# One-hot lanes of the destination side: compared by edge, turned by TensorE and copied by ScalarE, in place of id rows broadcast to all partitions

### Which function is being tuned?

```python
row, col = (edge_index[0], edge_index[1])
d_raw = (edge_weight / CUTOFF)[:, None]
edge_input = jnp.concatenate([x[row], x[col], edge_attr, d_raw], axis=-1)
h = jax.nn.silu(edge_input @ ew1 + eb1)
m_ij = jax.nn.silu(h @ ew2 + eb2)
agg = jax.ops.segment_sum(m_ij, row, num_segments=x.shape[0])
```

### What was edited?

The one-hot matrix is built with edges on partitions: a small operation takes each edge's lane in its tile (`dst_lane`, from the `dst` in the record), a compare with the row of lane numbers gives `dst_hot` in bf16, four transposes of TensorE turn it into PSUM, and a ScalarE copy writes `own_hot` in fp32. The broadcast load of the ids and SyncE's wait for its reader are dropped.

```diff
@@ -44,7 +44,7 @@
 CODE = 16
 CODE_WORDS = CODE // 2
 SLOTS = 8
-MAX_STEPS, LOGIT_STEPS, SLOT_STEPS, OWN_STEPS = 10, 4, 6, 5
+MAX_STEPS, LOGIT_STEPS, SLOT_STEPS, OWN_STEPS = 10, 4, 7, 5
 NO_GROUP = GROUPS + 1
 Z_SPARE = (NO_GROUP + 1) * GE
 Z_ROWS = Z_SPARE + SLOTS * GE
@@ -288,7 +288,8 @@
 
         at = 0
         xr, at = carve(at, [4, U, REC])
-        rows, at = carve(at, [4, U, P], I32)
+        dst_hot, at = carve(at, [4, U, P], BF16)
+        dst_lane, at = carve(at, [4, U])
         own_hot, at = carve(at, [4, U, P])
         x_t, at = carve(at, [4, GE])
         slot_in, at = carve(at, [4, U], I32)
@@ -425,14 +426,10 @@
                 if g.back(4).exists():
                     sp.wait_ge(S("x_transposed"), g.back(4).done())
                     sp.sem_inc(S("sp_go"), 1)
-                    sp.wait_ge(S("own_hot_ready"), g.back(4).done())
-                    sp.sem_inc(S("sp_go"), 1)
                     sp.wait_ge(S("slot_step"), g.back(4).done(SLOT_STEPS))
                     sp.sem_inc(S("sp_go"), 1)
                 for u in range(U):
                     sp.dma_start(xr[:, r, u, :], rec_d[bass.ds(firsts[u], P), :]).then_inc(S(f"rec_in{r}"), 16)
-                    sp.dma_start(rows[:, r, u], ids_d[1:2, bass.ds(firsts[u], P)].broadcast_to([P, P])
-                                 ).then_inc(S(f"rec_in{r}"), 16)
                     sp.dma_start(slot_in[:, r, u:u + 1], pos_d[bass.ds(firsts[u], P), :]).then_inc(S(f"rec_in{r}"), 16)
 
             edge_pipeline(sp, SUPER, 0, load_chunks)
@@ -703,6 +700,8 @@
                     if g.back(4).exists():
                         act.wait_ge(S("z_done"), g.back(4).done())
                     act.activation(x_t[0:KX, g.slot(4), :], ps[g.slot(2)][0:KX, :], ACT.Copy).then_inc(S("x_t_ready"), 1)
+                    act.activation(own_hot[:, g.slot(4)].rearrange("p u f -> p (u f)"), ps[4 + g.slot(2)][:, 0:GE // 2].bitcast(BF16), ACT.Copy
+                                   ).then_inc(S("x_t_ready"), 1)
 
             act.wait_ge(S("x_t_clear"), 1)
             edge_pipeline(act, SUPER, 4, bring)
@@ -873,8 +872,7 @@
                 if g is not None:
                     r = g.slot(2)
                     tiles = four(mybir.EngineType.PE, chunk_tile, g, NT - 1)
-                    pe.wait_ge(S("x_t_ready"), g.done())
-                    pe.wait_ge(S("own_hot_ready"), g.done())
+                    pe.wait_ge(S("x_t_ready"), g.done(2))
                     if g.back(2).exists():
                         pe.wait_ge(S("z_ready"), g.back(2).done())
                     for u in range(U):
@@ -888,9 +886,12 @@
                 g = of(1)
                 if g is not None:
                     r = g.slot(4)
-                    pe.wait_ge(S(f"rec_in{r}"), g.uses(4, 16 * 3 * U))
+                    pe.wait_ge(S(f"rec_in{r}"), g.uses(4, 16 * 2 * U))
                     if g.back(2).exists():
-                        pe.wait_ge(S("x_t_ready"), g.back(2).done())
+                        pe.wait_ge(S("x_t_ready"), g.back(2).done(2))
+                    pe.wait_ge(S("dst_hot_ready"), g.done())
+                    for u in range(U):
+                        pe.transpose(ps[4 + g.slot(2)][:, 0:GE // 2].bitcast(BF16)[:, u * P:(u + 1) * P], dst_hot[:, r, u, :], ident_b)
                     for u in range(U):
                         mm = pe.transpose(ps[g.slot(2)][0:KX, u * P:(u + 1) * P], xr[:, r, u, 0:KX], ident)
                     mm.then_inc(S("x_transposed"), 1)
@@ -1240,7 +1241,7 @@
                 def after(k):
                     dve.wait_ge(small, g.back(1).done(SLOT_STEPS) + k)
 
-                dve.wait_ge(S(f"rec_in{r}"), g.uses(4, 16 * 3 * U))
+                dve.wait_ge(S(f"rec_in{r}"), g.uses(4, 16 * 2 * U))
                 src_col = xr[:, r, :, REC - 2:REC - 1].bitcast(I32).rearrange("p u a -> p (u a)")
                 dst_col = xr[:, r, :, REC - 1:REC].bitcast(I32).rearrange("p u a -> p (u a)")
                 if g.back(1).exists():
@@ -1249,18 +1250,20 @@
                                          ).then_inc(small, 1)
                 dve.tensor_tensor(to_spare, spare[:, g.slot(SLOTS) * U:(g.slot(SLOTS) + 1) * U], slot_in[:, r], ALU.subtract).then_inc(small, 1)
                 dve.tensor_scalar(lane_i[:, r], src_col, P - 1, None, ALU.bitwise_and).then_inc(small, 1)
+                dve.scalar_tensor_tensor(dst_lane[:, r], dst_col, lane_col, lane_node[:, bass.ds(g.at * U, U)], ALU.add, ALU.subtract
+                                         ).then_inc(small, 1)
                 if g.back(4).exists():
-                    dve.wait_ge(S("z_done"), g.back(4).done())
-                dve.tensor_tensor(own_hot[:, r], rows[:, r],
-                                  lane_node[:, bass.ds(g.at * U, U)].unsqueeze(2).broadcast_to([P, U, P]), ALU.is_equal
-                                  ).then_inc(S("own_hot_ready"), 1)
+                    dve.wait_ge(S("x_transposed"), g.back(4).done())
+                after(4)
+                dve.tensor_tensor(dst_hot[:, r], lanes.unsqueeze(1).broadcast_to([P, U, P]),
+                                  dst_lane[:, r].unsqueeze(2).broadcast_to([P, U, P]), ALU.is_equal).then_inc(S("dst_hot_ready"), 1)
                 after(2)
                 dve.tensor_tensor(to_spare, to_spare, beyond, ALU.mult).then_inc(small, 1)
                 if g.back(SLOTS).exists():
                     dve.wait_ge(S(f"z_put{g.slot(SLOTS)}"), g.back(SLOTS).uses(SLOTS, 16 * U))
                 after(3)
                 dve.tensor_copy(z_out[:, g.slot(SLOTS), :, F_HID], lane_i[:, r]).then_inc(small, 1)
-                after(4)
+                after(5)
                 dve.tensor_tensor(slot[:, g.slot(SLOTS)], to_spare, slot_in[:, r], ALU.add).then_inc(small, 1)
 
             link(dve.memset(x_t, 0.0))
```

### What does the profiler show before the change?

One profiled execution on the slowest core, in us unless ns is written; L12 is line 12 of the kernel. 1 busy time (PEld: TensorE's weight loads), 2 busy tenths in 40 slices (PEclk: granted clock), 3 DMA queues, 4 the chain that ended last, 5 costly groups with the idle time before them and its releaser, 6 DMA issues.

```text
span 10704.7 us, 233492 instructions
## 1 busy us (share of the span) xinstructions
PE 7558.5 (71%) x50936; PEld 5970.2 (56%) x51163; DVE 5772.4 (54%) x26032; ACT 4639.8 (43%) x11438; POOL 6171.5 (58%) x7564
## 2 busy tenths in 40 slices
PE   2005655555565589999996888888887577777776
PEld 1004555455555478888874555555555455555555
DVE  5961111111111133333337888888988566666666
ACT  4001111111111134444434666666665577777775
POOL 0004555555555566666635666666665577777775
PEclk9997666666666699999995555555555555555555
DMA  2014444444445522222212222222224222112114
GB/s 86 0 43 82 82 82 81 81 82 82 82 82 81 80 75 71 71 71 71 71 37 54 52 52 52 52 52 52 52 51 40 28 29 29 29 29 29 29 29 28
DMA packets 1228355, 604.57 MB, mean 56 GB/s; under 512 B 857034, under 2 KB 1078269, under 8 KB 1227453
## 3 DMA queue, kind: packets, MB, share of 16 engines
q1 hardware_dynamic: 1058444, 277.96, 16.1%
q0 software_dynamic: 168976, 303.12, 12.8%
q10 hardware_dynamic: 320, 18.20, 0.5%
HBM read 465.25 MB, written 151.48 MB: 58 GB/s over the span
## 4 chain that ended last, share of the span: by engine, by line
issue 25%; PE 24%; SPq 21%; DVE 18%; DMA 3%; POOL 3%; DVEq 3%; ACT 2%; another core or an unknown queue 1%; POOLq 0%; ACTq 0%
SPq L434 6%; SPq L433 6%; SPq L436 6%; PE ps_all L908 4%; PE ps_all L1043 4%; PE ps_all L918 4%; PE ps_all L935 4%; DMA arena<-table,arena 3%; POOL arena L653 3%; PE ps_all L932 3%; DVE acc L1173 2%; DVE shift L1438 1%; SPq L368 1%; DVE arena L1442 1%; PE ps_all L1019 1%
## 5 line engine op out<-in xcount | busy, mean ns | idle before, releaser
L653 POOL DMA_INDIRECT arena<-table,arena x3616 | 3473.2, 961 | 1670.6 <-issue 990.7
L603 POOL DMA_INDIRECT z_s<-arena x1660 | 1598.2, 963 | 1482.1 <-ACT arena L698 1055.7
L1043 PE MATMUL ps_all<-arena 128*128 128x132 f32 (+1 forms) x7232 | 1809.5, 429 | 1.8 <-DVE acc L1500 1.8
L1043 PEld LDWEIGHTS ps_all<-arena 128*128 128x128 f32 x7232 | 1605.8, 325 | 2.6 <-issue 2.6
L705 ACT ACTIVATE arena<-ps_all 18x512 f32<-18x512 f32 x415 | 243.6, 587 | 3073.4 <-PE ps_all L895 3068.1
L774 ACT ACTIVATE arena<-lanes_b,arena 128x128 bf16<-128x128 bf16 x3616 | 1148.2, 387 | 702.0 <-DVE arena L1371 698.3
L1248 DVE SCALAR_TENSOR_TENSOR arena<-arena,lane_rest 128x4 f32<-128x4 int32 (+1 forms) x415 | 93.6, 225 | 2507.5 <-DMA arena<-pos_d 2507.5
L895 PE MATMUL ps_all<-ident,arena 128*18 128x128 f32 x1660 | 368.9, 366 | 1293.7 <-DMA arena<-pos_d 1293.7
L1397 DVE TENSOR_REDUCE arena<-ps_all 128x2 f32<-128x1024 f32 x904 | 1101.9, 1219 | 17.0 <-PE ps_all L1060 17.0
L1060 PE MATMUL ps_all<-arena,pick 28*128 28x512 bf16 (+1 forms) x2260 | 1076.1, 594 | 0.7 <-DVE arena L1397 0.7
L895 PEld LDWEIGHTS ps_all<-ident,arena 128*18 128x18 f32 x1660 | 145.8, 108 | 1440.6 <-DMA arena<-pos_d 1293.9
(11 more groups left out here) (253 smaller groups left out, 15550.1 us busy)
## 6 DMA issues: line engine op xcount, KB each, us to landing
arena<-z_s SPq DMA_DIRECT2D x452, 264.0 KB, 2.7
arena<-ids_d SPq DMA_DIRECT2D x1660, 64.0 KB
arena<-table,arena POOLq DMA_INDIRECT x3616
arena<-rec_d SPq DMA_DIRECT2D x1660, 10.0 KB
arena<-pos_d SPq DMA_DIRECT2D x1660, 0.5 KB
z_s<-arena POOLq DMA_INDIRECT x1660
rec_d<-in_rec ACTq DMA_DIRECT2D x1, 16160.0 KB, 60.1
arena<-ids_d SPq DMA_DIRECT2D x904, 4.0 KB
```

The costliest lines, as they stand in the source:

```text
L603: pool.indirect_dma_start(z_s, bass.IndirectOffsetOnAxis(ap=slot[:, g.slot(SLOTS), u:u + 1], axis=0), z_out[:, g.slot(SLOTS), u, :], None) ...
L653: pool.indirect_dma_start(g_rows[:, r, u * step + CODE_WORDS:(u + 1) * step], None, tables[n], bass.IndirectOffsetOnAxis(ap=ids[:, r, 0, u ...
L1043: mm = pe.matmul(ps[6][:, 0:out_w], a_hot_f[:, g.slot(4), u, :], g_msg[:, g.slot(4), u * out_w:(u + 1) * out_w], start=(u == 0), stop=(u = ...
```

### How fast was the old version?

| | |
|---|---|
| time, median of 3 runs | 10701.28 us (10700.89 to 10701.34) |
| the profiled execution | 10706.27 us, span 10704.7 us |
| TensorE busy | 7558.5 us (71%) |
| VectorE busy | 5772.4 us (54%) |
| ScalarE busy | 4639.8 us (43%) |
| GpSimd busy | 6171.5 us (58%) |
| mean DMA throughput | 56 GB/s |
| granted TensorE clock, mean | 0.68 of full speed |
| scatters of `z_out` (L603), from first to last start | 845.7 to 3780.9 us |

### What was expected?

The prediction took SyncE's queue to bound the `bring` step, then GpSimd at 5.4 us: from 7.1 to 5.4 or 5.5 us over about 410 steps, 650 to 700 us less, giving 10040 us, range 9950 to 10190.

### Faster or slower?

Run time went down by 8.8%.

The kernel after takes 9755.6 us (median of 8 runs, 9747.83 to 9758.23) against 10700.43 us before on the same chip; the ratio is 0.9116, 95% interval 0.9106 to 0.9126. That is 945 us less. The profiled execution has a span of 9755.0 us and a mean granted clock of 0.723 (before: 10704.7 us and 0.68).

The account below looks back on a forecast made before the run.

Parts of the forecast that it names:

- What fills the step is SyncE's queue: `bring` stage: SyncE's twelve transfers make 6.9 us, the whole step; without four broadcasts and one wait, 4.9 us.
- The next limit is GpSimd: `bring` stage after the change: GpSimd's four scatters and the pauses between them limit the step, at 5.4 us.
- The border term: `bring` stage: GpSimd's pause before the first scatter of a step, put at 0.60 us.
- What is added lies elsewhere: `bring` stage: the added work falls on VectorE (about 0.2 us and a compare), ScalarE (0.53 us) and TensorE (at most 1.5 us).
- TensorE's bound of 5.7 us a step: `bring` stage: TensorE with four added bf16 transposes takes at most 5.7 us a step, less if granted more than 0.66.
- The lockstep of compare, turn, copy and product: `bring` stage: the new round not overlapped with the transposes, 7.6 us a step, about 10920 us; chance of slower 0.03.
- The other stages don't change: Everything outside the `bring` stage, attention layers included, was to keep its time; the whole gain was 650 to 700 us.
- the GpSimd term: `bring` stage: GpSimd's time a step, 4 x 0.963 + 3 x 0.33 + 0.60 = 5.4 us.

### Why the prediction missed

The prediction named 10040 us, with a range of 9950 to 10190. The direction was right and the time too high by 284 us. The main cause of the gain is that SyncE's queue of transfers, which set the step of the `bring` stage (the loops that make one row of `z` per edge), lost four of twelve issues a step: 756 of the 945 us. The second cause, 187 us, where the prediction had said that the other stages don't change, is that VectorE's loop of the first attention layer got a better place in its instruction stream.

- **"What fills the step is SyncE's queue" was right, and shown.** With one broadcast of the same bytes in place of four, the kernel before took 10053.46 us and the stage 2305.8 us in place of 2942.0. With four loads of 0.5 KB a step added to the kernel after, it took 10562.77 us and the stage 2987.9 us in place of 2185.9. The step follows the number of transfers and not their bytes.
- **"The next limit is GpSimd" was right, its size slightly off.** The forecast summed four scatters of 963 ns, three pauses of 0.33 us and 0.60 us at the border to 5.4 us, and took 5.4 to 5.5 us a step. Measured over the 415 steps of the stage it was 2185.9 / 415 = 5.27 us. The border term failed: 0.60 us had been read at a border where ScalarE's copy, the input of the scatter, had ended only 0.3 us before GpSimd was free (2502.70 and 2502.99 us). In the trace before, the 26 borders with such a margin (0.2 to 0.4 us) have a median pause of 0.62 us, and the seven with a margin of 0.8 us or more one of 0.30; after the change the input is steps ahead, and the border is 0.30 us like any other pause. The mean scatter rose from 963 to 1007 ns, about 0.18 us a step against that. The stage gave 756 us where 650 to 700 were forecast.
- **"What is added lies elsewhere" was right.** The new transposes, compare and copy overlap. TensorE's bound of 5.7 us a step was far too high: it was busy 3.4 us, with a granted clock of 0.86 in place of 0.66, and a bf16 transpose took 237 ns where the bound had taken the 366 ns of an fp32 one. The lockstep of compare, turn, copy and product, feared as the way to a slower kernel, did not form: the scatters ran on 1.26 us apart.
- **"The other stages don't change" was wrong.** This step accounts for 187 of the 284 us; the GpSimd term, 5.44 us where 5.27 were measured, accounts for about 70 us of the remaining 97 over 415 steps. The first attention layer became 187 us shorter (2567.4 to 2380.7 us) with its code unaltered. The change had made VectorE's program 42 instructions longer ahead of the attention loops. With 42 idle instructions put there in the kernel before, and nothing else, it went from 10698.85 to 10513.92 us, with the layer at 2382.0 us. With 86 more in the kernel after, it went back up to 9949.2 us, just below the predicted range, with the layer at 2565.7 us. What changes is VectorE's pause where the loop jumps back: in the layer, VectorE's idle time in which it waited for nothing that the profile shows was 266.9 us before and 81.7 us after, and the queue that loads instructions moved 584 packets of 8 KB before and 50 after, five a round with the longer pause and none with the shorter. In all 53 rounds before, VectorE went on 1.3 to 1.5 us after the end of a packet that had started within the pause. The second layer had the same pauses before, 224 us of them at the jump, and became only 2 us shorter when each went from 4.1 to 1.5 us: VectorE is busy 1597 of 2287 us there and has slack.

The Trainium skill, on the page "Runtime: NRT & Kernel Launch", in the section "Instruction fetch mechanics", states that an engine streams its instructions in order through a small memory, and that a taken branch whose target is not in the present window has to fetch it before it goes on. The trace agrees in kind: five packets of instructions in every round, and a pause of 3.9 us at the jump that ends shortly after the first of them. The page gives blocks of 16 KiB; here the packets that went with the pauses have 8 KB. A shift of 128 instructions brought the longer pause back. By an estimate, that shift is 8 KB too, at the 64 bytes that the same page, in the section "What's in a NEFF", gives for an instruction.

What stays open: the packets and the pause go together in all six kernels, and in the three with the longer pause VectorE went on 1.0 to 1.5 us after the end of a packet in each of 159 pauses of the first layer; no run moved the packets alone, so that VectorE waits for them is read from this timing. Why a loop needs five packets a round in one placement and none in another isn't known: only three places of VectorE's loop were tried (0, 42 and 128 instructions on), and where between them the border lies isn't known either.

### What carries over to other kernels?

Where small transfers are issued one after another on one queue, count issues and their spacing first: 0.51 us each, for 0.5 KB and for 64 KB alike, filled a step here, and computing the same data on engines with slack was cheaper than loading it. When an edit lengthens or shortens an engine's program, compare the instruction queue's packets and the idle time at loop jumps in every later stage, also in those that it doesn't touch: here a loop with five instruction packets in each round lost 3.4 us a round (45.3 against 41.9 us), and 42 idle instructions ahead of it gave them back. A pause read at a border counts as a cost of the next limit only if the engine's input had long been ready when it was read: 0.6 us here with the input 0.3 us old, 0.30 us with older input.

### What did the runs show of the hardware that was not expected?

- The place of a loop of 356 instructions in VectorE's program is worth about 185 us in a layer of 2567 us: a jump back of 3.9 us against 1.4 us, with 581 to 584 packets of instructions beside the longer pause and 50 to 53 beside the shorter (298 where SyncE's loop had such pauses). About 1.1 us of either pause is a load of registers; in the longer one, VectorE goes on 1.0 to 1.5 us after the end of an instruction packet. SyncE showed the same when four loads a step were added to its loop: 4.1 us once in eight steps, against 1.2 to 1.3 us, and 298 packets.
- TensorE did more work per step in less time: 3.4 us in place of 4.2, with four transposes more, with a granted clock of 0.86 in place of 0.66, a mean of the two levels of 2.4 and 1.2 GHz; its pauses had become shorter, from 2.9 to 2.0 us a step. One product's mean went from 414 to 339 ns.
- The mean scatter of GpSimd rose from 963 to 1007 ns at a median of 958 ns in both kernels: 222 of 1660 scatters took over 1.1 us after the change, 26 before. No run was made on why.
